# A graph layer on one core: places stored by ScalarE, node dots spread, x loaded early, other chunk sizes

**Profiler page.** How to read it: one execution, slowest core, us unless ns; L and a number is a source line. 1 busy time by engine, 2 the same in 40 slices (tenths; PEclk the granted TensorE clock), 3 DMA queues, 4 the chain that set the end, 5 groups by cost and what they waited for, 6 DMA issues and landing times.

```text
span 1149.1 us, 23381 instructions
## 1 busy us (share of the span) xinstructions
PE 736.7 (64%) x6015; PEld 532.5 (46%) x6016; DVE 807.4 (70%) x3424; ACT 566.0 (49%) x1772; POOL 768.8 (67%) x825
## 2 busy tenths in 40 slices
PE   1245655718877655536685466855878878548996
PEld 0123223606655222315562255624656656447886
DVE  6477777847888877746678676675767877337797
ACT  4323223826665223434652435542666667438775
POOL 2057777777777777777777777777777777775002
PEclk9655556957889555556885567756977989769999
DMA  9999998897976648588894867958776864598733
GB/s 331 353 366 364 368 323 247 256 375 234 324 246 207 206 139 284 144 291 273 266 310 137 276 195 259 316 173 269 275 242 224 252 198 147 170 351 273 251 125 112
DMA packets 203978, 291.67 MB, mean 254 GB/s; under 512 B 19367, under 2 KB 144518, under 8 KB 203750
## 3 DMA queue, kind: packets, MB, share of 16 engines
q1 hardware_dynamic: 158116, 156.28, 43.9%
q10 hardware_dynamic: 20738, 81.31, 20.6%
q0 software_dynamic: 25024, 52.90, 12.9%
HBM read 158.94 MB, written 131.47 MB: 253 GB/s over the span
## 4 chain that ended last, share of the span: by engine, by line
POOL 41%; issue 17%; PE 15%; DVE 10%; SPq 2%; DMA 2%; DVEq 1%; ACT 1%; POOLq 0%; ACTq 0%
POOL ordered_rows L560 41%; PE psum L900 9%; DVE junk L1130 3%; PE psum L811 2%; DMA back<-ordered_rows 1%; SPq L467 1%; PE psum L943 1%; PE psum L806 1%; SPq L382 1%; DVE ring L978 1%; DVE row_parts L1124 1%; DVE chosen L1143 1%; DMA feed<-in_edge_attr 1%; DVE bits L1098 1%; DVE acc L1199 1%
## 5 line engine op out<-in xcount | busy, mean ns | idle before, releaser
L560 POOL DMA_INDIRECT ordered_rows<-feed,dest x782 | 752.6, 962 | 294.2 <-issue 236.5
L900 PE MATMUL psum<-back,hots 128*128 128x129 f32 x2128 | 332.3, 315 | 43.5 <-DVE hots L1230 37.6
L900 PEld LDWEIGHTS psum<-back,hots 128*128 128x128 f32 x2128 | 297.2, 220 | 81.3 <-issue 79.0
L707 ACT ACTIVATE apart<-lanes,back 128x128 bf16<-128x128 bf16 x504 | 161.4, 389 | 268.0 <-PE psum L900 209.6
L661 ACT ACTIVATE feed<-feed 128x128 f32<-128x128 f32 (+1 forms) x784 | 239.8, 388 | 2.0
L1130 DVE SCALAR_TENSOR_TENSOR junk<-feed,psum 128x128 bf16<-128x128 f32 x784 | 197.7, 278 | 0.7 <-DVE group_rows L988 0.6
L806 PE MATMUL psum<-base_parts,pick 32*128 32x400 bf16 x196 | 69.7, 447 | 137.3 <-DVE chosen L1143 135.3
L860 PE MATMUL psum<-score_parts,place_hot 128*128 128x50 bf16 x2352 | 93.2, 199 | 98.4 <-DVE row_parts L1124 26.4
L653 ACT ACTIVATE feed<-leaky 128x8 f32<-128x8 f32 (+2 forms) x98 | 20.4, 208 | 253.7 <-DVE leaky L1157 249.6
L860 PEld LDWEIGHTS psum<-score_parts,place_hot 128*128 128x128 bf16 x2352 | 87.1, 106 | 118.4 <-issue 57.0
L1124 DVE TENSOR_TENSOR row_parts<-psum,ring 128x400 f32<-128x400 f32 x98 | 56.0, 571 | 83.7 <-PE psum L813 83.3
(11 more groups left out here) (160 smaller groups left out, 689.5 us busy)
## 6 DMA issues: line engine op xcount, KB each, us to landing
back<-ordered_rows ACTq DMA_DIRECT2D x123, 528.0 KB
ordered_rows<-empty SPq DMA_DIRECT2D x16, 3696.0 KB, 18.0
feed<-in_edge_attr SPq DMA_DIRECT2D x97, 512.0 KB, 12.8
place_rows<-places SPq DMA_DIRECT2D x98, 256.0 KB, 5.5
ordered_rows<-feed,dest POOLq DMA_INDIRECT x782
ordered_rows<-empty ACTq DMA_DIRECT2D x3, 3696.0 KB, 24.5
back<-ordered_rows SPq DMA_DIRECT2D x10, 528.0 KB
self_part<-acc ACTq DMA_DIRECT2D x1, 3234.0 KB, 14.3
```

What stands on the lines that cost most here:

```text
L560: pool.indirect_dma_start(out=ordered, out_offset=bass.IndirectOffsetOnAxis(ap=dest[:, n:n + 1], axis=0), in_=feed[:, n * ROW:(n + 1) * RO ...
L707: act.activation(apart[:, v * P:(v + 1) * P], lanes[:, :], ACT.Abs, bias=tags[:, u, PLACE:PLACE + 1], scale=-1.0).then_inc(apart_done, 1)
L900: last = pe.matmul(psum[:, bass.ds(outs[u], FEAT + 1)], hots[:, hot_buffer(k) * GT + u, :], back[:, n:n + FEAT + 1], start=False, stop=u = ...
```

**Timings so far.**

| | us |
|---|---|
| median of 3 runs (1148.02 to 1149.74) | 1148.73 |
| the profiled execution's own time | 1150.82 |
| its span in the trace | 1149.1 |
| TensorE matmul busy | 736.7 (64%) |
| VectorE busy | 807.4 (70%) |
| ScalarE busy | 566.0 (49%) |
| GpSimd busy, 752.6 of it the scatters | 768.8 (67%) |

**Task.**

```python
h = jnp.maximum(_layernorm(x, axis=-1), 0.0)
edge_h = jnp.concatenate([h[src], edge_embed], axis=1)     # 100000 x 256
edge_m = jnp.einsum('ef,of->eo', edge_h, a)
powers = -jax.nn.leaky_relu(edge_m @ a_2[0], negative_slope=0.2)
edge_e = jnp.exp(powers)
e_rowsum = jax.ops.segment_sum(edge_e, src, num_segments=6250)
e_rowsum = jnp.where(e_rowsum == 0.0, 1e-12, e_rowsum)
h_prime = jax.ops.segment_sum(edge_e[:, None] * edge_m, src, num_segments=6250)
out = x + h_prime / e_rowsum[:, None]
```

**Patch.** ScalarE stores the places (two DMAs) right after it has copied them, and issues two fills, instead of three, once they are stored; SyncE did the stores before. The node dots are issued in three parts, before the count of the first chunk's windows, before its bases, and behind them, each dot waiting for its own relu; group 0's ranks come before the scores and its edge dots behind them. The mask ring is turned by 14 slots, so that the ring's part in which x lands at the end is free after group 73; x is loaded ahead of the last round's hand-over, and the nodes' own rows in one load behind the start of chunk 3. The chunks have 1, 4, 5, 3 and 1 rounds; `PLAN` follows them.

```diff
-CHUNKS = [2, 4, 4, 3, 1]
+CHUNKS = [1, 4, 5, 3, 1]
...
-ROWS = 32
+ROWS = 64
+SHIFT = 14
...
-    ("stats",), ("hots", 0), ("base", 0), ("nodes",), ("feed", 0, 2), ("table", 0), ("feed", 2, 5), ("feed", 7, 4, "hots", 1),
-    ("base", 1), ("feed", 11, 3), ("table", 1), ("feed", 14, 7, "self"),
-    ("pairs", 0, 0, 3, 21, 4), ("feed", 33, 4, "hots", 2), ("base", 2), ("feed", 37, 5), ("table", 2), ("feed", 42, 9),
-    ("pairs", 1, 0, 2, 51, 4), ("feed", 59, 4, "hots", 3), ("base", 3), ("feed", 63, 2), ("table", 3),
-    ("pairs", 1, 2, 4, 65, 4), ("feed", 73, 2, "hots", 4), ("base", 4), ("feed", 75, 2), ("table", 4),
-    ("pairs", 1, 4, 5, 77, 2), ("pairs", 2, 0, 4, 79, 4), ("pairs", 2, 4, 5, 95, 3),
+    ("stats",), ("hots", 0), ("dots", 0, 12), ("count", 0), ("dots", 12, 17), ("base", 0), ("dots", 17, WINDOWS), ("nodes",),
+    ("feed", 0, 1), ("feed", 1, 5, "hots", 1), ("base", 1), ("feed", 6, 1), ("feed", 7, 5), ("table", 0), ("feed", 12, 9, "self"),
+    ("table", 1), ("pairs", 0, 0, 2, 21, 4), ("feed", 29, 5, "hots", 2), ("base", 2), ("feed", 34, 1), ("table", 2), ("feed", 35, 9),
+    ("pairs", 1, 0, 3, 44, 4), ("feed", 56, 3, "hots", 3), ("pairs", 1, 3, 5, 59, 4), ("base", 3), ("feed", 67, 3), ("table", 3),
+    ("feed", 70, 9), ("pairs", 2, 0, 2, 79, 4), ("feed", 87, 1, "hots", 4), ("base", 4), ("feed", 88, 1), ("table", 4),
+    ("pairs", 2, 2, 4, 89, 3), ("pairs", 2, 4, 5, 95, 3), ("pairs", 2, 5, 6, 98, 0),
...
+def ring_slot(g):
+
+    return (g + SHIFT) % RING
...
+        own_rows = feed[:, 0:WINDOWS * FEAT].rearrange("p (w f) -> p w f", f=FEAT)
...
-        FILL_AHEAD = STEP_ROUNDS - ROUNDS + 2
+        FILL_AHEAD = 8
...
-            sp.wait_ge(placeT_copied, BLOCKS)
-            for b in range(BLOCKS):
-                n = min(P, TILES - b * P)
-                sp.dma_start(places[b * P:b * P + n, :], placeT[0:n, b * P:(b + 1) * P]).then_inc(place_stored, 16)
-            sp.wait_ge(place_stored, 16 * BLOCKS)
+            sp.wait_ge(place_stored, 32)
...
-            fills = CHUNKS[0] + 1
+            fills = 2
+            while fills < CHUNKS[0] + 1:
+                fill(fills, 0)
+                fills += 1
...
-            for k in range(RG):
-                pass_on(ROUNDS - 1, k, False, last=True)
-            sp.wait_ge(leaky_done, GROUPS)
-            sp.wait_ge(dest_done, GROUPS)
-            sp.wait_ge(self_saved, 16)
+            sp.wait_ge(leaky_done, LAST_OVER + 1)
+            sp.wait_ge(dest_done, LAST_OVER + 1)
             for dst, part in x_windows(fin_x):
                 sp.dma_start(dst, part).then_inc(final_loaded, 16)
             own = self_part.rearrange("p (w r) -> p w r", r=ROW)
-            sp.dma_start(self_early, own[:, 0:SELF_EARLY, 0:FEAT]).then_inc(final_loaded, 16)
+            for k in range(RG):
+                pass_on(ROUNDS - 1, k, False, last=True)
...
-            sp.dma_start(self_late, own[:, SELF_EARLY:WINDOWS, 0:FEAT]).then_inc(final_loaded, 16)
+            sp.wait_ge(self_saved, 16)
+            sp.dma_start(own_rows, own[:, :, 0:FEAT]).then_inc(final_loaded, 16)
...
+            act.wait_ge(placeT_copied, BLOCKS)
+            whole = (BLOCKS - 1) * P
+            act.dma_start(places[0:whole, :].rearrange("(b p) f -> p b f", p=P),
+                          placeT[:, 0:whole].rearrange("p (b f) -> p b f", f=P)).then_inc(place_stored, 16)
+            act.dma_start(places[whole:TILES, :], placeT[0:TILES - whole, whole:whole + P]).then_inc(place_stored, 16)
...
+            act.wait_ge(place_stored, 32)
+            for r in range(2):
...
-                dve.wait_ge(std_done, 1)
-                dve.reciprocal(rstd[:, :], rstd[:, :]).then_inc(rstd_done, 1)
-
-            def nodes():
+
+            def node_dots(lo, hi):
 
                 dve.wait_ge(weights_copied, 4)
-                dve.wait_ge(relu_done, WINDOWS)
-                for w in range(WINDOWS):
+                for w in range(lo, hi):
+                    dve.wait_ge(relu_done, w + 1)
                     dve.scalar_tensor_tensor(out=node_terms[:, w, :], in0=acc[:, w * ROW:w * ROW + FEAT], scalar=1.0,
                                              in1=node_w[:, :], op0=ALU.mult, op1=ALU.mult,
                                              accum_out=score[:, w:w + 1]).then_inc(dots_done, 1)
+
+            def nodes():
+
+                dve.wait_ge(std_done, 1)
+                done(dve.reciprocal(rstd[:, :], rstd[:, :]))
...
-            def start_group(g, todo=(), c=None, part=None):
-
-                slot = g % SLOTS
+            def start_ranks(g):
+
                 dve.wait_ge(landed, g + 1)
                 dve.tensor_scalar(place_hot[:, :], place_rows[:, bass.ds(g % PLACE_BUFS, 1), :].rearrange("p a n -> p (a n)"),
                                   lane[:, :], None, ALU.is_equal).then_inc(place_hot_done, 1)
 
                 dve.wait_ge(rank_ready, g + 1)
                 dve.tensor_tensor(row_parts[:, :, :], bank(SCORES, 0, GT * BUCKETS).rearrange("p (t w) -> p t w", w=BUCKETS),
-                                  hots_ring[:, bass.ds(g % RING, 1), :].rearrange("p a (t w) -> p (a t) w", w=BUCKETS),
+                                  hots_ring[:, bass.ds(ring_slot(g), 1), :].rearrange("p a (t w) -> p (a t) w", w=BUCKETS),
                                   ALU.mult).then_inc(rank_picked, 1)
+
+            def start_dots(g, todo, c, part):
...
+            def start_group(g, todo=(), c=None, part=None):
+
+                start_ranks(g)
+                start_dots(g, todo, c, part)
...
-                    start_group(0)
+                    start_ranks(0)
                     nodes()
+                    start_dots(0, (), None, None)
```

More of the change, by code:

```diff
@@ L61 @@
 X_PART = 12
-SELF_EARLY = 36
 LAST_TILES = COLS + 1 - (GROUPS - 1) * GT
@@ L218, in gnn_kernel @@
         tiles_to = sb("tiles_to", [ROWS, BUCKETS], F32)
-        tiles_before = sb("tiles_before", [ROWS, BUCKETS], F32)
+        tiles_before = sb("tiles_before", [ROWS, 2, BUCKETS], F32)
         zed = sb("zed", [P, GT], F32)
@@ L241, in gnn_kernel @@
         src_place = picked[:, 0:TILES].bitcast(I32)
-        assert RING * GT * BUCKETS - 4 * TILES >= FIRST_GROUP[2] * GT * BUCKETS
+        FIN_SLOTS = -(-2 * WINDOWS * FEAT // (GT * BUCKETS))
+        LAST_OVER = max(g for g in range(GROUPS) if ring_slot(g) < FIN_SLOTS)
         a_sb = hots[:, 14:16, :].rearrange("p c f -> p (c f)")
@@ L277, in gnn_kernel @@
             place16_done first_done started_done pairs_done table_done place_made placeT_done placeT_copied place_stored
-            weights_step weights_copied consts_done stats_done mean_done var_done std_done rstd_done
+            weights_step weights_copied consts_done stats_done mean_done var_done std_done
             self_done self_copied self_saved parts_done acc_zero
@@ L284, in gnn_kernel @@
          place16_done, first_done, started_done, pairs_done, table_done, place_made, placeT_done, placeT_copied, place_stored,
-         weights_step, weights_copied, consts_done, stats_done, mean_done, var_done, std_done, rstd_done,
+         weights_step, weights_copied, consts_done, stats_done, mean_done, var_done, std_done,
          self_done, self_copied, self_saved, parts_done, acc_zero,
@@ L305, in gnn_kernel @@
         fin_x = ring[:, 0:2 * WINDOWS * FEAT].bitcast(F32).rearrange("p (w f) -> p w f", f=FEAT)
[L306 to L311, removed]
+        own_rows = feed[:, 0:WINDOWS * FEAT].rearrange("p (w f) -> p w f", f=FEAT)
+        assert WINDOWS * FEAT <= RG * GT * ROW and ROUNDS % 2 == 0
         last_T = hots[:, 0:2 * NW, :].rearrange("p (s k) f -> p s k f", s=2)
@@ L335, in gnn_kernel @@
         LAST = len(CHUNKS) - 1
-        FINAL_LOADS = (WINDOWS - 1) // X_PART + 1 + 2
+        FINAL_LOADS = (WINDOWS - 1) // X_PART + 1 + 1
         LAST_STEP = STEP_ROUND[LAST] * RG
@@ L427, in _ @@
                     fills += 1
-            assert fills == FILL_AHEAD + 2 and ROUNDS - 3 + FILL_AHEAD == STEP_ROUNDS - 1
+            assert fills == FILL_AHEAD + 2 and ROUNDS - 3 + FILL_AHEAD >= STEP_ROUNDS - 1
             def later_round(r, c):
-                fill(r + FILL_AHEAD, c)
+                if c is not None:
+                    fill(r + FILL_AHEAD, c)
                 for k in range(RG):
@@ L435, in later_round @@
                     load((r + 1) * RG + k, ((r + 1) % 2) * RG + k, k)
-            for c in range(2, len(CHUNKS)):
-                rounds = [r for r in range(2, ROUNDS - 2) if fill_chunk[r + FILL_AHEAD] == c]
+            for c in [*range(1, len(CHUNKS)), None]:
+                rounds = [r for r in range(2, ROUNDS - 2) if (fill_chunk + [None] * FILL_AHEAD)[r + FILL_AHEAD] == c]
                 if len(rounds) < 3:
@@ L583, in _ @@
                 pool.wait_ge(self_scaled, n // 2 * NW + NW)
-                pool.tensor_tensor(fin_x[:, at, :], fin_x[:, at, :], own_rows(at.start, NW), ALU.add).then_inc(pool_added, 1)
```

(27 more changed lines are left out.)

**Forecast.** GpSimd's back-to-back scatters were taken to bound the kernel up to the last feeds, the sorted steps behind the last fed group. Sum: 1148.7 - 19 + 2 - 9 + 2 = 1124.7 us; predicted 1125, range 1116 to 1135.

**After the run.** The kernel now needs 0.86% more time.

| | before | changed |
|---|---|---|
| median, us | 1149.24 | 1159.21 |
| lowest to highest, us | 1148.02 to 1150.98 | 1158.40 to 1159.99 |
| the profiled execution's own time, us | 1150.82 | 1158.40 |
| its span, us | 1149.1 | 1156.6 |
| first and last scatter start, us | 65.4, 1055.1 | 43.8, 1050.5 |

The ratio of changed to before is 1.0086 (95% interval 1.0068 to 1.0103): the kernel became about 10 us slower. Forecast was 1125 us.

What follows compares the result with a forecast made beforehand.

Steps and rivals of the forecast that it cites:

- head 19 us earlier: Kernel start: places stored before the fills, dots beside ScalarE's relus; first scatter at about 46 us, 19 us earlier.
- 2 us of stall: Before chunk 1: its five fills must land about 71 us after the first scatter, DMA queues full; 2 us allowed.
- 9 us won at the end: Tail: some 26 us empty before chunk 3 go, 7 more steps cost 16.8 us; net 9 us.
- 2 us lost to the load of x: Tail: the earlier x load perhaps delays the last feeds by 2 us.
- the last feeds and steps: Tail: chunk 2 one round longer, its 7 steps behind the last feed, 16.8 us.
- The gap ahead of chunk 3: From about 994 to 1020.73 us, VectorE and TensorE wait behind SyncE's loads; some 26 us, gone with x loaded earlier.
- The way to the other side: Chunk 1's fills land some 30 us late, GpSimd and later scatters stall; about 1153 us; chance of slower 0.03.

Runs made afterwards that it cites:

- the fastest version: Changed kernel with old chunks and plan, x behind chunk 3's first read-backs, chunk 0's three fills by ScalarE, FILL_AHEAD 7 instead of 8: 1121.09 us, 0.9757 of the kernel before.

**Why the prediction was wrong.**

The forecast was 1125 us, by: head 19 us earlier, 2 us of stall, 9 us won at the end, 2 us lost to the load of x. Measured were 1159.2.

**The main cause is the new chunk sizes with their plan, and it lies in the last feeds and steps, not in the scatters.** The changed kernel with the old chunks and plan, and all else of the change, took 1132.7 us against 1159.2, and was 1.5% faster than the kernel before. Its last scatter started at 1051.2 us, and that of the changed kernel at 1050.5. Both had lost most of the head start by then, at different places. So the 26.5 us between the two are not in the scatters: the last feed came 10.4 us later with the new chunks, at 1006 us, and 7 more steps were left behind it. The forecast counted 16.8 us for those 7 steps and nothing for later feeds. Its sum failed in three terms: the stall, the load of x, and the last feeds and steps.

*The fills of chunk 1, its largest miss.* The forecast said "I allow 2 us of stall". With one round in chunk 0, five fills of 3.8 MB each must land 71 us behind the first scatter. GpSimd sat 15.28 us in front of chunk 1, and 17.0 us were lost between the first and the last scatter. The term was too small because the forecast took GpSimd, with a scatter each 1.27 us, for the bound up to the last feeds. In the changed kernel, until chunk 1 begins, the bound is what the DMA engines must move first. Views of equal stretches of the kernel before (start and end, length, GpSimd's busy time and instructions, granted clock, DMA share, GB/s):

```profile
40.00:130.00 90.00, 49.35 (x51) 0.50 1.05 355
130.00:170.00 40.00, 30.30 (x32) 0.50 0.98 335
```

and of the changed one:

```profile
40.00:130.00 90.00, 54.09 (x56) 1.00 1.05 365
130.00:170.00 40.00, 28.72 (x30) 1.00 1.03 373
```

The DMA share is at 1 in both, 0.98 and above, and the GB/s moved rise by 3% and by 11%; what was issued sooner did not land sooner by as much. The Trainium skill says of DMAs that are started from several engines ("DMA: Bandwidth & Descriptors", section "Issuing engines are not separate DMA queues") that all of them end on the same 16 engines, so that only the time to start them is saved. The trace agrees as far as it goes, with 365 GB/s after the change and 355 before it.

Two runs show that it is bytes and not the order of these fills: with chunk 1's fills issued earlier the wait fell to 3.4 us, but the early groups were fed up to 14 us later, the last scatter was at 1052.3 and the time 1161.6; with one unused fill of 3.8 MB more the last scatter came 10.4 us later and the time was 1168.8. But a DMA share of 1 does not by itself hold GpSimd up. The kernel before has it too, and its 82 scatters up to 170 us start 1.28 us apart in the mean, against 1.27 over the whole kernel.

*The head.* The forecast's first scatter at 46 us was nearly right, 43.8 was measured, and the mechanism (places before the fills, dots beside the relus) was too. But of 21.6 us only 4.6 were left at the last scatter: 1.6 were lost ahead of the second group and 15.0 at chunk 1. With old chunks and x at its old place, the first scatter came 14.8 us earlier and the last one 1.9. This is not the fate of every early start: the change issues one fill more in the first two rounds than the kernel before, ten and not nine, which the forecast did not price. In the fastest version, with old chunks and nine fills, the first scatter came 13.1 us earlier and the last one still 10.4; with ten fills and all else the same it was 4.4.

*The load of x.* It was sized at 2 us and cost 11 to 12: with it moved behind chunk 3's first read-backs the changed kernel took 1147.8 us. SyncE issues x in one row of 12.55 us; before that is over it can't tell VectorE that group 91 has landed, and VectorE sits 13.92 us. The price is not in x's bytes but in the order of one engine's queue, which the forecast did not follow. In the changed kernel nothing made the delay good. With old chunks the same move brought the last feed 13 us forward and the time only 6.6, since the last chunk's read-back then waited for the last scatter.

*The last feeds and steps.* The forecast took the last feed to shift as the scatters do. At group 87 the changed kernel was 17.6 us ahead of the kernel before (879.7 against 897.3 us), and at the last feed it was 15.9 behind. x has 12.6 us of that turn, by which the last feed came earlier without its load there. For the rest, the new plan feeds groups 87 and 88 with no steps between, while it sorts chunk 4, and VectorE's timeline of the changed kernel shows the hole (`hots` is a step's mask):

```profile
868.45 0.68 DVE L1248 TENSOR_TENSOR hots<-psum,back 128x512 f32<-128x512 f32 x1
...
870.73 0.17 DVE L1175 SCALAR_TENSOR_TENSOR leaky<-zed 128x8 f32<-128x8 f32 x1
870.81 0.68 DVE L1248 TENSOR_TENSOR hots<-psum,back 128x512 f32<-128x512 f32 x1
...
879.68 0.17 DVE L1175 SCALAR_TENSOR_TENSOR leaky<-zed 128x8 f32<-128x8 f32 x1
...
896.72 0.17 DVE L1175 SCALAR_TENSOR_TENSOR leaky<-zed 128x8 f32<-128x8 f32 x1
...
907.15 0.68 DVE L1248 TENSOR_TENSOR hots<-psum,back 128x512 f32<-128x512 f32 x1
```

No step begins between 870.81 and 907.15 us, and from group 87 to group 90 it takes 40.1 us, where the kernel before took 24.6. That kernel has such a hole too, from 740.21 to 788.99 us at groups 73 to 76: the sorting is not new there, only its place.

The gap ahead of chunk 3, 26 us long, did go, and here the forecast's reason was right: in the kernel before, moving the loads alone won 18.8 us. But the change pays with 49 steps behind the last feed, from 1006 to 1129 us, 123 us and not 117.6. One round of chunk 2 put back among the feeds, by a plan with 3 feeds to a round, took 1134.5 us (ratio 0.988 against 0.998 for the same kernel with the change's plan).

The sum again, on the forecast's 1124.7: head 2.6 less; 15 more, since 17.0 us and not 2 were lost between first and last scatter; 9 to 10 more for x; 5 more for the 49 steps. That makes about 1151 to 1152. The other 7 or 8 us came in ahead of the last feed, between feeds 87 and 97; that the place of the hole makes them is argued from the traces, and no run took it away by itself.

The way to the other side that the forecast named, late fills, did happen, with 15 us in place of the 30 it was given there; the load of x and the plan's last part added the rest.

**What to carry to other kernels.**

Before a start is pulled forward, look at the DMA share of the stretch that follows it. Where it is at 1, add up the bytes that must land before each point at which an engine waits, and divide by the GB/s of that stretch: here 3.8 MB too many in it cost 6 to 10 us at the last scatter, while an early start with no bytes more kept most of its gain. A load with time to spare does not belong in front of a signal that another engine waits for, in the queue of the engine that gives the signal; put it behind the last urgent issue. And count the steps that are left when the last input is in: here a round of steps cost 4 us among the feeds and 17 behind them.

**What the hardware showed unexpectedly.**

The clock granted to TensorE between 40 and 170 us was 0.50 of its full 2.4 GHz, 1.2 GHz, in the kernel before, and 1.00 after the change. In the kernel before TensorE had no matmul from 40 to 60 us; in the changed one it was busy 9.5 of these 20 us. The doubled clock bought nothing at GpSimd: from 40 to 170 us it was busy 82.8 us with 86 scatters, and 79.7 us with 82 before, although the first of them came 21.6 us sooner. The level is not a matter of the kernel alone. Of 27 more executions of the kernel before, 20 had a mean clock of 0.71 to 0.73 and took 1146.3 to 1153.8 us, and 7 had 0.79 to 0.80 and took 1144.9 to 1151.7 us. What decides between them no run shows, and hardly any time hangs on it.
